# Mixture of experts with one sorted group of 23 tiles instead of two of 15, its results scattered to their tokens, and the second attention's keys and values made in the experts' stage

### What does this kernel compute?

```python
def moe(xf, router_w, w_fc, b_fc, w_proj, b_proj):        # xf: 4096 tokens x 128
    probs = softmax(xf @ router_w.T)                      # 8 experts
    topk_probs, topk_idx = top_k(probs, 2)
    topk_probs = topk_probs / sum(topk_probs)
    combine = zeros((N, E)).at[arange(N)[:, None], topk_idx].add(topk_probs)
    h = gelu_new(einsum('nc,ech->neh', xf, w_fc) + b_fc)  # 512 hidden
    out = einsum('neh,ehc->nec', h, w_proj) + b_proj
    return einsum('nec,ne->nc', out, combine)

x = x + L0_attn(ln(x))                 # time mix
x = x + L0_xattn(ln(x), ctx, ctx)      # k = ctx @ Wk.T + bk, v = ctx @ Wv.T + bv
x = x + moe(ln(x))
x = x + L1_attn(ln(x))                 # state space
x = x + L1_xattn(ln(x), ctx, ctx)      # k = ctx @ Wk.T, v = ctx @ Wv.T, other weights
x = x + L1_ffn(ln(x))
```

### What does the change do?

- The array of sorted rows has a fixed region of 4096 rows for each expert (65 spots of 512 rows with one that stays empty), so a slot no longer depends on the counts of other batches. A row has 132 words: the row, its place in the result, the code of its second expert, and two words for its share.
- Routing goes by quarters of eight batches; a quarter's rows can be scattered when its slots are known.
- There is one group: 23 tiles at most, and all are computed. The first waits for all 64 scatters.
- Each tile's VectorE work has four small operations more (the place and the weight of each row), and the copy of the result rows out of PSUM becomes a multiplication by the weight.
- The results go straight to their tokens' rows by four indirect DMAs for each tile; eight plain loads bring them back, and two additions for four batches join them to x.
- The keys and values of the second attention are made in the experts' block, behind the routing on TensorE and ScalarE and ahead of the tiles, and no longer in the first attention.
- The clearing in the time mix covers 65 x 512 rows of 528 bytes instead of 30 x 512 rows of 512 bytes.

```diff
-    zeros = mem.take(W)
+    zeros = mem.take(CH * ROW)
...
-            for n in range(NT):
-                at = n % TILES * TILE
-                sp.dma_start(sorted_h[n // TILES][at:at + TILE, :].rearrange("(p j) c -> p (j c)", j=CH), zeros).then_inc(cleared, 16)
-            sp.wait_ge(cleared, NT * 16)
+            for n in range(SPOTS):
+                sp.dma_start(sorted_h[n * TILE:(n + 1) * TILE, :].rearrange("(p j) c -> p (j c)", j=CH), zeros).then_inc(cleared, 16)
+            sp.wait_ge(cleared, SPOTS * 16)
...
-    def tensor_turn(self, pe, it, free):
-        mem, e, a = self.mem, self.pe, self.act
+    def tensor_turn(self, pe, it, free=None):
+        mem, e, a, l = self.mem, self.pe, self.act, self.layer
         for p in range(2):
-            free(it, p)
-            pe.wait_ge(self.loaded[p], it * 16 + 16)
+            if free:
+                free(it, p)
+            pe.wait_ge(self.loaded[p], (it + self.loads) * 16 + 16)
             pe.wait_ge(a.sem, a.done(it - 1, f"cT{p}"))
             for j in range(CH):
-                last = pe.transpose(mem.bank(4 + p)[:, j * S:(j + 1) * S], self.cn[0:S, p, j, :], mem.mat("ident")[0:S, 0:S])
+                last = pe.transpose(mem.bank(self.turn_bank + p)[:, j * S:(j + 1) * S], self.cn[0:S, p, j, :], mem.mat("ident")[0:S, 0:S])
             last.then_inc(e.sem, 1)
         for p in range(2):
             pe.wait_ge(a.sem, a.done(it, f"cT{p}"))
-            for l in range(2):
-                pe.wait_ge(a.sem, a.previous(it, p, f"k{l}"))
-                pe.matmul(mem.bank(l)[:, 0:CH * S], mem.mat(f"kT{l}"), self.cT[:, p], start=True, stop=True).then_inc(e.sem, 1)
-            for l in range(2):
-                pe.wait_ge(a.sem, a.previous(it, p, f"v{l}"))
-                for j in range(CH):
-                    last = pe.matmul(mem.bank(2 + l)[0:S, j * C:(j + 1) * C], self.cT[:, p, j * S:(j + 1) * S],
-                                     mem.mat(f"vT{l}"), start=True, stop=True)
-                last.then_inc(e.sem, 1)
+            pe.wait_ge(a.sem, a.done(it - 1, f"k{p}"))
+            pe.matmul(mem.bank(p)[:, 0:CH * S], mem.mat(f"kT{l}"), self.cT[:, p], start=True, stop=True).then_inc(e.sem, 1)
+            pe.wait_ge(a.sem, a.done(it - 1, f"v{p}"))
+            for j in range(CH):
+                last = pe.matmul(mem.bank(2 + p)[0:S, j * C:(j + 1) * C], self.cT[:, p, j * S:(j + 1) * S],
+                                 mem.mat(f"vT{l}"), start=True, stop=True)
+            last.then_inc(e.sem, 1)
...
-GROUPS = 2
-GB = B // GROUPS
+RQ = 4
+RB = B // RQ
 TILE = W
-TILES = GB * T * 2 // TILE + E - 1
-NT = GROUPS * TILES
-MOE_CONST = [("tri", T), ("keep_b", B * E), ("keep_e", GROUPS * E), ("steps", 4), ("tile_no", TILES)]
+ROW = C + 4
+SPOTS = E * B * T // TILE + 1
+SPOTS_OF_ONE = B * T // TILE
+NT = (2 * B * T + E * (TILE - 1)) // TILE
+DUMP = NT * TILE
+MOE_CONST = [("tri", T), ("place", B), ("expert_base", E), ("keep", E * (RB + 1)), ("steps", SPOTS_OF_ONE), ("tile_no", NT), ("unused", NT * CH)]
...
+            with sp.Fori(0, NIT) as it:
+                context.load_turn(sp, it)
+            sp.wait_ge(dn.sem, dn.done(0, "codes"))
+
+            def load_fc(n):
                 it, p = turn_of(n)
-                sp.wait_ge(scattered[n // TILES], GB * 2 * 16)
-                sp.wait_ge(eh.sem, eh.done(it - 1, f"t{p}"))
-                sp.dma_start(raw_h[:, p], tile_of(sorted_h, n)).then_inc(h_loaded[p], 16)
                 sp.wait_ge(df.sem, df.done(it - 1, f"w{p}"))
                 e = sp.value_load(expert_of[0:1, n:n + 1], min_val=0, max_val=E - 1)
                 sp.dma_start(raw_f[:, p], w_moe[bass.ds(e, 1), :, 0:W].rearrange("a p w -> p (a w)")).then_inc(f_loaded[p], 16)
+
+            def load_rows(n):
+                it, p = turn_of(n)
+                if n == 0:
+                    sp.wait_ge(scattered, B * 2 * 16)
+                sp.wait_ge(eh.sem, eh.done(it - 1, f"t{p}"))
+                sp.wait_ge(dq.sem, dq.done(it - 1, f"weight{p}"))
+                at = sp.value_load(spot_of[0:1, n:n + 1], min_val=0, max_val=SPOTS - 1)
+                spots = sorted_h.rearrange("(s p j) c -> s p (j c)", p=128, j=CH)
+                sp.dma_start(raw_h[:, p].rearrange("p j c -> p (j c)"), spots[bass.ds(at, 1)].rearrange("a p w -> p (a w)")).then_inc(h_loaded[p], 16)
 
             def load_proj(n):
                 it, p = turn_of(n)
@@ -1335,120 +1366,146 @@
                 e = sp.value_load(expert_of[0:1, n:n + 1], min_val=0, max_val=E - 1)
                 sp.dma_start(raw_p[:, p], w_moe[bass.ds(e, 1), :, W:2 * W + BIASES].rearrange("a p w -> p (a w)")).then_inc(p_loaded[p], 16)
 
-            def store(n):
-                it, p = turn_of(n)
-                sp.wait_ge(dy.sem, dy.done(it, f"r{p}"))
-                sp.dma_start(tile_of(sorted_y, n), y_rows[:, p]).then_inc(stored[p], 16)
-
-            for n in range(-6, NT):
-                if 0 <= n + 6 < NT:
-                    load_rows(n + 6)
-                if 0 <= n + 5 < NT:
-                    load_proj(n + 5)
-                if n >= 0:
-                    store(n)
+            load_fc(0)
+            load_proj(0)
+            load_fc(1)
+            load_rows(0)
+            load_rows(1)
+            for n in range(1, NT):
+                load_proj(n)
+                if n + 1 < NT:
+                    load_fc(n + 1)
+                    load_rows(n + 1)
+
+            for p in range(2):
+                sp.wait_ge(stored[p], (NT + 1 - p) // 2 * CH * 16)
+            results = sorted_y[DUMP:, :].rearrange("(b t k) c -> t b k c", t=T, k=2)
+            for c in range(NCH):
+                sp.dma_start(back_rows[c], results[:, c * CH:(c + 1) * CH]).then_inc(back[c], 16)
...
-            pool.wait_ge(r.sem, r.done(0, "slots"))
-            for g in range(GROUPS):
-                for b in range(g * GB, (g + 1) * GB):
+            for q in range(RQ):
+                pool.wait_ge(ds.sem, ds.done(q, "slots"))
+                for b in range(q * RB, (q + 1) * RB):
                     for k in range(2):
-                        pool.indirect_dma_start(sorted_h[g], bass.IndirectOffsetOnAxis(slots[:, k, b:b + 1], 0), h_rows[:, b, :],
-                                                None).then_inc(scattered[g], 16)
-            for g in range(GROUPS):
-                pool.wait_ge(scattered[g], GB * 2 * 16)
-            for g in range(GROUPS):
-                for p in range(2):
-                    pool.wait_ge(stored[p], ((g + 1) * TILES + 1 - p) // 2 * 16)
-                for b in range(GB):
-                    for k in range(2):
-                        pool.indirect_dma_start((back_a, back_b)[g][:, k, b, :], None, sorted_y[g],
-                                                bass.IndirectOffsetOnAxis(slots[:, k, g * GB + b:g * GB + b + 1], 0)).then_inc(back[0 if g == 0 else 1 + b // 4], 16)
+                        pool.indirect_dma_start(sorted_h, bass.IndirectOffsetOnAxis(slots[:, k, b:b + 1], 0), h_rows[:, b, :],
+                                                None).then_inc(scattered, 16)
+            for n in range(NT):
+                it, p = turn_of(n)
+                pool.wait_ge(dy.sem, dy.done(it, f"r{p}"))
+                for j in range(CH):
+                    pool.indirect_dma_start(sorted_y, bass.IndirectOffsetOnAxis(dest[:, n, j:j + 1], 0), y_rows[:, p, j, :],
+                                            None).then_inc(stored[p], 16)
...
+            normed(0)
+            normed(1)
+            top_two(0)
+            normed(2)
+            find_slots(0)
+            top_two(1)
+            normed(3)
+            find_slots(1)
+            for q in (2, 3):
+                top_two(q)
+                find_slots(q)
+            find_tiles()
+            dve.wait_ge(dn.sem, dn.done(0, "codes"))
...
             def rows(it, p, final=False):
                 dve.wait_ge(eb.sem, eb.done(it, f"b{p}"))
-                dve.wait_ge(stored[p], it * 16)
-                dve.tensor_copy(y_rows[:, p].rearrange("p j c -> p (j c)"), bank(7)).then_inc(dy.sem, 1)
+                dve.wait_ge(stored[p], it * CH * 16)
+                dve.wait_ge(dq.sem, dq.done(it, f"weight{p}"))
+                mine = weight[:, bass.ds(it * 2 + p, 1), :].rearrange("p a j -> p (a j)")
+                dve.tensor_tensor(y_rows[:, p], bank(7).rearrange("p (j c) -> p j c", j=CH), mine.unsqueeze(2).broadcast_to([128, CH, C]),
+                                  ALU.mult).then_inc(dy.sem, 1)
+
+            def places(it, p):
+
+                at = bass.ds(it * 2 + p, 1)
+                places, mine, theirs = dest[:, at, :].rearrange("p a j -> p (a j)"), weight[:, at, :].rearrange("p a j -> p (a j)"), code_of[:, at]
+                dve.wait_ge(h_loaded[p], it * 16 + 16)
+                dve.scalar_tensor_tensor(to[:, p], raw_h[:, p, :, C + 1], theirs, raw_h[:, p, :, C], ALU.is_equal, ALU.add).then_inc(dq.sem, 1)
+                dve.wait_ge(dq.sem, dq.done(it, f"to{p}"))
```

(194 more changed lines are left out.)

252 lines of the change are left out of this document (120 added, 132 removed).

### What does the profiler show before the change?

One profiled execution on the slowest core, in us unless ns is written; L12 is line 12 of the kernel. 1 busy time (PEld: TensorE's weight loads), 2 busy tenths in 40 slices (PEclk: granted clock), 3 DMA queues, 4 the chain that ended last, 5 costly groups with the idle time before them and its releaser, 6 DMA issues. The chain is left out here.

```text
span 1269.8 us, 24630 instructions
## 1 busy us (share of the span) xinstructions
PE 891.0 (70%) x7516; PEld 624.0 (49%) x7516; DVE 876.8 (69%) x1606; ACT 766.0 (60%) x1311; POOL 369.1 (29%) x428
## 2 busy tenths in 40 slices
PE   2864997689999601999999019568669999295007
PEld 1433775456666401788887004235337667242007
DVE  4998674256666530888887648887787777566994
ACT  3973554557777401988887018844448888267774
POOL 0000002256656147710381620000267666000000
PEclk9995998889999855999999559658879999698558
DMA  9200001111110003655573200000101110000002
GB/s 323 79 1 0 1 0 37 42 30 31 33 36 6 8 31 108 203 173 166 181 208 110 62 21 1 1 0 1 47 4 40 42 40 3 1 1 0 0 0 66
DMA packets 54932, 67.71 MB, mean 53 GB/s; under 512 B 5673, under 2 KB 32329, under 8 KB 54730
## 3 DMA queue, kind: packets, MB, share of 16 engines
q1 hardware_dynamic: 50616, 58.04, 15.0%
q0 software_dynamic: 4096, 8.40, 2.3%
q10 hardware_dynamic: 146, 0.36, 0.1%
HBM read 34.66 MB, written 22.02 MB: 45 GB/s over the span
## 5 line engine op out<-in xcount | busy, mean ns | idle before, releaser
L1024 DVE TENSOR_REDUCE attention<-psum 128x16 f32<-128x1232 f32 x64 | 92.3, 1441 | 100.3 <-PE psum L1155 100.3
L1104 ACT ACTIVATE attention<-psum 128x512 f32<-128x512 f32 x192 | 111.0, 595 | 36.1 <-PE psum L1162 35.7
L1162 PE MATMUL psum<-pack,attention 128*128 128x128 f32 x768 | 113.6, 285 | 6.6 <-ACT attention L1104 1.5
L1178 PE MATMUL psum<-attention 128*32 128x128 f32 x3072 | 111.8, 279 | 6.3
L1085 ACT ACTIVATE attention<-attention 128x1232 f32<-128x1232 f32 x64 | 78.8, 1232 | 45.8 <-DVE attention L1027 45.7
L958 POOL MEMSET attention<- 128x3072 f32 x2 | 5.3, 2660 | 338.8 <-POOLq L477 187.5
L1162 PEld LDWEIGHTS psum<-pack,attention 128*128 128x128 f32 x768 | 83.7, 143 | 30.5 <-issue 16.2
L1588 PE MATMUL psum<-experts_split 128*128 128x512 f32 x240 | 97.1, 405 | 1.0 <-DVE experts_split L1460 0.4
L1027 DVE TENSOR_TENSOR attention<-psum,attention 128x1232 f32<-128x1232 f32 x64 | 92.2, 1441 | 2.9
L1590 PE MATMUL psum<-experts_split 128*128 128x512 f32 x240 | 94.1, 392 | 0.0
L1589 PE MATMUL psum<-experts_split 128*128 128x512 f32 x240 | 93.8, 391 | 0.0
(11 more groups left out here) (306 smaller groups left out, 2374.1 us busy)
## 6 DMA issues: line engine op xcount, KB each, us to landing
experts<-in_w_moe SPq DMA_DIRECT2D x30, 260.0 KB, 3.6
sorted_h<-time_mix SPq DMA_DIRECT2D x30, 256.0 KB, 3.0
experts<-sorted_h SPq DMA_DIRECT2D x30, 256.0 KB, 3.9
experts<-in_w_moe SPq DMA_DIRECT2D x30, 256.0 KB, 2.7
sorted_y<-experts SPq DMA_DIRECT2D x30, 256.0 KB, 3.8
attention<-attention SPq DMA_DIRECT2D x16, 154.0 KB
attention<-kv SPq DMA_DIRECT2D x16, 154.0 KB
pack<-in_pack SPq DMA_DIRECT2D x1, 2364.5 KB, 12.7
```

Of the source, the lines that this page charges most:

```text
L1024: dve.tensor_reduce(by_group(mx[:, n % 2].unsqueeze(2))[:, :, :, 0], scores, AX.X, ALU.max).then_inc(d.sem, 1)
L1104: act.activation(pT[:, k], bank(4 + (NK * n + k) % 2), ACT.Copy).then_inc(af.sem, 1)
L1162: last = pe.transpose(bank(4 + (NK * n + k) % 2)[:, grp * T:(grp + 1) * T], prob[:, n % 2, grp * GS + 128 * k:grp * GS + 128 * k + 128], m ...
L1178: last = pe.matmul(bank(6 + n % 2)[rows, at:at + T], lhs[:, k, rows], pT[:, k, grp * T:(grp + 1) * T], start=(k == 0), stop=(k == NK - 1))
```

### What were the times without the change?

| | before |
|---|---|
| median of 3 runs | 1270.69 us |
| the profiled execution's own time | 1271.58 us |
| span of its trace | 1269.8 us |
| granted TensorE clock, mean | 0.844 |
| TensorE busy | 891.0 us (70%) |
| VectorE busy | 876.8 us (69%) |
| ScalarE busy | 766.0 us (60%) |
| GpSimd busy | 369.1 us (29%) |
| DMA, queue of the plain transfers | 58.04 MB |
| DMA, queue of the GpSimd | 8.40 MB |

### Faster or slower?

The edit saved 3.0% of the run time.

The kernel with the change takes 1233.45 us (median of 4 runs, 1233.31 to 1234.2), against 1271.4 us before; the ratio is 0.970, with a 95% interval of 0.9685 to 0.9719. The profiled execution has a span of 1231.5 us, 38.3 us less than the 1269.8 of before. Forecast was 1231 us, in a range of 1214 to 1250.

A forecast was written before the change was run, and what follows sets the result against it. The experts' block was taken as bound in turn by routing, GpSimd's issue of scatters, TensorE's tiles and the gathers behind the last tile. Terms: -11 + 26 - 37 - 18 = -40 us, so 1231 us, range 1214 to 1250.

The forecast's parts named there:

- The second attention's keys and values moved out of the first attention: First attention's opening: removing about 64 small and 8 wide matmuls is worth some 11 us.
- First tile 26 us later: Experts' block: first scatter at about 441 us, 64 take 81 us, landing and load 5; first tile at 527.
- The first scatter before all slots are known, by working in quarters: Experts' routing: working in quarters puts the first scatter of rows at about 441 us.
- Tiles 37 us less, at 6.7 us each: Experts' tiles: VectorE comes level with TensorE; 23 tiles take 154 us instead of 191.
- The way to end slower that was forecast: Tiles paced by VectorE and GpSimd at 8.5 us, 196 in all, tail gaining nothing: 1290 us; slower's chance 0.04.
- A tile's four scatters of results, forecast at 1.27 us each: GpSimd beside the tiles: four scatters of 1.27 us each stay under the pace of 6.7 us a tile.
- Behind the last tile 18 us less: Tail: four scatters, eight loads and about 20 us of additions and statistics, some 32 us instead of 50.
- The larger clearing stayed hidden: Time mix: the clearing of the larger array should end inside it.

### Why was the prediction right?

The time came out 2.5 us from the forecast of 1231 us. Each stage moved the way that was forecast, but two terms were off by about 4 us in opposite directions and cancelled, so that the total is so close is partly luck. Main cause of the result: one group of experts' tiles needs 23 tiles where two groups needed 30, and the tiles took 150.1 us instead of 191.0. Computing 30 tiles in the new kernel brought it from 1233.45 to 1279.9 us (one execution), above the 1271 us of before. Point by point:

- **The second attention's keys and values moved out of the first attention, forecast 11 us less: held, on a count that was off.** The estimate priced 64 small and 8 wide matmuls that leave a stretch in which the TensorE was busy 27.14 of 30 us; it was 64 and 16, and the TensorE's busy time for this work there fell from 27.3 to 15.8 us. The experts' routing began 10.9 us earlier. With the work put back the kernel took 1243.75 us, 10.3 more.
- **First tile 26 us later: right in kind, short by 4.** It came 30.2 us later, counted from the start of the routing. From the first of the 64 scatters of rows to the first tile it took 85.9 us, as forecast (86). The step that was mis-sized is the first scatter, put 14.3 us behind the routing's start; it was 18.6. There the VectorE waited 4.42 us for the first quarter's logits (the line below). Ahead of these the TensorE turned the rows of two quarters, the second's for some 2 us (421.3 to 423.4), at a granted clock of 0.62 (415 to 425 us) and then 0.50, which is the lower level of 1.2 GHz. What part of the 4.3 us this order or the clock makes isn't shown, as no run changed them:

```profile
426.65 0.22 DVE L1421 TENSOR_REDUCE x_norm<-psum 128x8 f32<-128x64 f32 x1 [4.42 <-PE psum L1656]
```

- **The first scatter before all slots are known, by working in quarters: held, and worth 18.3 us.** With the first scatter held until all slots were known the kernel took 1251.75 us.
- **Tiles 37 us less, at 6.7 us each: held, a little better.** They took 40.9 us less at 6.53 us each, against 6.35 before. The VectorE, put level with the TensorE by its four small operations, was indeed what stretched them: with those operations left out, and the weighting of the rows with them, a tile took 6.37 us and the kernel 1229.1. The way to end slower that was forecast, VectorE and GpSimd pacing the tiles at 8.5 us, didn't come.
- **A tile's four scatters of results, forecast at 1.27 us each, under the tiles' pace: wrong as a reading, harmless to the tiles.** They were to take 5.1 us a tile. Next to the tiles the four filled the GpSimd's whole 6.53 us, because each that begins inside a 128x1024 subtraction of the VectorE is held until its end. Yet with plain stores in their place a tile still took 6.47 us, so they cost the tiles 0.06 us each.
- **Behind the last tile 18 us less: 16.1.** It was figured as 50 to 32 us; from the last product's start to the next block it was 55.0 to 38.9. Of the 55.0 the estimate left out 5 us. It also had the VectorE mostly waiting beside the gathers of before, where it was busy 14.41 of the first 20 us and 6.31 of the next 20. On the new side the mis-sized step is the number of scatters behind the last tile: the forecast had four, and it was 13, since the last three tiles come out faster than the GpSimd issues (nine more at 1.26 us are 11.4 us). Part of that was made up by the additions and statistics, which took 16.3 us (694.46 to 710.8) against the 20 forecast. With plain stores in place of the scatters the loads of the results started 13.9 us earlier, the stretch took 26.8 us, and the kernel 1219.2 us.
- **The larger clearing stayed hidden: held.** Its 65 transfers were issued from 17.5 to 61.3 us, and the first attention began at 203.2 us instead of 203.0.

The scatters of results are the price still paid in the new kernel: with plain stores the kernel took 14.3 us less, of which 12.1 us lie behind the last product. How much of the 85.9 us in front could be hidden, with tiles that start before all rows are scattered, wasn't tried.

### What carries over to other kernels?

Padding is priced by the number of groups: merging two sorted groups saved seven computed tiles and 41 us, and was worth 30 us of a later start. A stage in which one engine only issues descriptors is the place for work that another stage waits for, if that work needs other engines: 10.3 us came from a move alone. When results are scattered from a pipeline, count the issues left when the pipeline drains, not the issue rate beside it.

### What did the runs show of the hardware that was not expected?

An indirect DMA's issue on the GpSimd takes 0.96 us alone, and 1.37 to 1.93 us when it begins inside a VectorE subtraction of 128x1024 elements with two inputs in SBUF; it then ends 0.82 to 0.84 us behind the subtraction, wherever it began (40 cases). The mean over the 92 scatters of results was 1.27 us, without the gap of 0.30 us between two issues, against 0.96 for the 64 in front, which met only small VectorE operations or none. An issue that began inside a 128x512 multiplication with one input in PSUM kept its 0.95 us. The reverse costs little: a 128x512 subtraction that starts 0.02 us ahead of an issue took 0.74 us instead of 0.69.

An engine that is never idle need not be the bottleneck: the GpSimd issued without a pause at 6.53 us a tile and at 6.37 us a tile, as the VectorE's round went.
